# Attention in half-body steps: weighted values and scores of both batches in one block, four PSUM banks in rotation

### Which function is being tuned?

```python
def _attention(x, W_qkv, W_out, b_out):        # 16 heads of 64, T = 128, INNER = 1024
    q, k, v = jnp.split(x @ W_qkv, 3, axis=-1)
    ...
    attn = jnp.einsum('bqhd,bkhd->bhqk', q, k) * scale
    attn = jax.nn.softmax(attn, axis=-1)
    out = jnp.einsum('bhqk,bkhd->bqhd', attn, v).reshape(Bq, Tq, INNER)
    return out @ W_out + b_out
...
x = x + g_msa * _attention(_modulate(_layernorm(x), sh_msa, sc_msa), W_qkv, W_out, b_out)
x = x + g_mlp * _ff(_modulate(_layernorm(x), sh_mlp, sc_mlp), W1, b1, W2, b2)
```

### What does the change do?

A body is now two half-bodies. Each begins with the weighted values of both batches (those of the second half one half-body later than before, so in the next body), followed by the scores of both batches; then come transposes of one batch, projections, transposes of the other batch and more projections. The first value chunk of the second head half is projected in the body that uses it. The four halves of the two working banks serve all uses in turn, by a table with one count of "full" and one of "free" for each. There are a third buffer of probabilities, a second of turned probabilities and two of the turned x; x is turned for the pair after next. One value copy goes from ScalarE to VectorE, which also keeps the low part of the second batch's weighted values until after a row maximum. The label sums move to the next body.

```diff
-    t_ps = [g.bank[2][:, 512 * n:512 * n + 512] for n in range(2)]
-    proj_ps = [g.bank[3][:, 512 * n:512 * n + 512] for n in range(2)]
+    A, B_, C, D_ = range(4)
+    work_ps = [g.bank[2][:, 0:512], g.bank[3][:, 0:512], g.bank[3][:, 512:1024], g.bank[2][:, 512:1024]]
...
+    BODY = (("pv_e0", A), ("pv_e1", D_), ("tp_e00", C), ("tp_e01", A), ("qk0a", B_), ("qk0b", D_), ("tp_e10", C),
+            ("tp_e11", A), ("v1a", B_), ("qk0c", D_), ("out", C), ("qk0d", A),
+            ("pv_o0", B_), ("pv_o1", D_), ("tp_o00", A), ("tp_o01", B_), ("qk1a", C), ("v1b", D_), ("tp_o10", A),
+            ("tp_o11", B_), ("qk1b", C), ("qk1c", D_), ("xt", B_), ("qk1d", A), ("v0a", D_), ("v0b", C))
...
     def tensor(pe):
...
+        def body(s):
+            prev, nxt = step_from(s, -1), step_from(s, 1)
+
+            if more(s, -1):
+                probs_v(prev, 1, 0)
+                probs_v(prev, 1, 1)
+            scores(s, 1, 0)
+            scores(s, 1, 1)
+            turn_p(s, 0, 0)
+            project_qk(s, "qk0a")
+            project_qk(s, "qk0b")
+            turn_p(s, 0, 1)
+            if at(s, 0):
+                pe.wait_ge(g.part_split[5], 1)
+            project_v(s, "v1a")
+            project_qk(s, "qk0c")
+            if more(s, -1):
+                project_out(s, 0)
+                project_out(s, 1)
+            project_qk(s, "qk0d")
+
+            probs_v(s, 0, 0)
+            probs_v(s, 0, 1)
+            scores(nxt, 0, 0)
+            scores(nxt, 0, 1)
+            if more(s, -1):
+                turn_back(s)
+            turn_p(s, 1, 0)
+            project_qk(s, "qk1a")
+            project_v(s, "v1b")
+            turn_p(s, 1, 1)
+            project_qk(s, "qk1b")
+            project_qk(s, "qk1c")
+            if more(s, 2):
+                turn_x(s, "xt", step_from(s, 2))
+            project_qk(s, "qk1d")
+            project_v(s, "v0a")
+            project_v(s, "v0b")
...
     def scalar(act):
...
+            exps(s, 1, 0, 6, 2)
+            save(s, "qk0c")
+            exps(s, 1, 1, 0, 5)
+            save(s, "qk0d")
+            exps(s, 1, 1, 5, 3)
...
+            exps(nxt, 0, 0, 5, 2)
+            save(s, "qk1d")
+            exps(nxt, 0, 0, 7, 1)
+            exps(nxt, 0, 1, 0, 8)
...
     def vector(dve):
...
+            save_oT_high(s, 0, 0)
+            save_oT_low(s, 0, 0)
+            save_oT_high(s, 0, 1)
+            invert_sums(s, 1, 1)
+            row_max(nxt, 0, 0)
+            if more(s, -1):
+                residual(s)
+            save_oT_low(s, 0, 1)
+            save_turned(s, 1, 0)
+            row_max(nxt, 0, 1)
+            save_turned(s, 1, 1)
+            edges.parts["sum_cells"](dve, s.n)
             if at(s, 1):
                 graph.parts["set_constants"](dve)
...
             if more(s, 2):
+                modulate(s, "xt", second)
+            save_v(s, "v0a")
+            invert_sums(nxt, 0, 0)
```

More of the change, by code:

```diff
@@ L390, in attention_phase @@
     shsc = sb("shift_scale", [128, 2, 2])
-    xT_hi = sb("xT_hi", [128, 2 * T], F32R)
-    xT_lo = sb("xT_lo", [128, 2 * T], F32R)
+    xT_hi = [sb(f"xT_hi{n}", [128, 2 * T], F32R) for n in range(2)]
+    xT_lo = [sb(f"xT_lo{n}", [128, 2 * T], F32R) for n in range(2)]
     qk = g.wide[:].rearrange("p (c w b t) -> p c w b t", c=CHUNKS, w=2, b=2)
@@ new lines, in attention_phase, with uses @@
+    LAST_BODY = (("pv_e0", A), ("pv_e1", D_), ("tp_e00", C), ("tp_e01", A), ("v1a", B_), ("v1b", D_), ("tp_e10", C),
+                 ("tp_e11", A), ("out", C), ("pv_o0", B_), ("pv_o1", D_), ("tp_o00", A), ("tp_o01", B_),
+                 ("tp_o10", A), ("tp_o11", B_))
+    AFTER = (("out", C), ("pv_e0", D_), ("pv_e1", A))
+    QK0, QK1 = ("qk0a", "qk0b", "qk0c", "qk0d"), ("qk1a", "qk1b", "qk1c", "qk1d")
+    def uses(n):
+        if n < 0:
+            return PROLOGUE
+        if n == PAIRS:
+            return AFTER
+        if n == PAIRS - 1:
+            return LAST_BODY
+        absent = ("pv_e0", "pv_e1", "out") if n == 0 else ("xt",) if n == PAIRS - 2 else ()
+        return tuple(use for use in BODY if use[0] not in absent)
@@ new lines, in bank_of, with count_to @@
+    def bank_of(s, name):
+        return dict(uses(s.n) if isinstance(s.n, int) else BODY)[name]
+    def count_to(s, name, freed):
+        bank = bank_of(s, name)
+        counted = lambda use: use[1] == bank and not (freed and use[0] in ("xt0", "xt"))
+        if not isinstance(s.n, int):
+            return (s.n - 1) * sum(1 for use in BODY if counted(use)) + count_to(Step(0, 1), name, freed)
+        before = sum(1 for n in range(-1, s.n) for use in uses(n) if counted(use))
+        names = [use[0] for use in uses(s.n)]
+        return before + sum(1 for use in uses(s.n)[:names.index(name) + 1] if counted(use))
@@ L426, in attention_phase @@
     shsc_ready = sem("shsc_ready")
+    xT_modulated = sem("xT_modulated")
     xT_split = sem("xT_split")
     gated = sem("gated")
-    proj_full = [sem(f"proj_full{n}") for n in range(2)]
-    proj_saved = [sem(f"proj_saved{n}") for n in range(2)]
+    bank_full = [sem(f"bank_full{n}") for n in range(4)]
+    bank_free = [sem(f"bank_free{n}") for n in range(4)]
     scores_ready = sem("scores_ready")
@@ L435, in attention_phase @@
     p_ready = sem("p_ready")
[L436 to L471, removed]
-    def run_bodies(eng, body, last_body):
[L474 to L478, removed]
+    def wait_free(eng, s, name):
+        eng.wait_ge(bank_free[bank_of(s, name)], count_to(s, name, True))
@@ new lines, in wait_empty, with wait_full, unit_of, p_of @@
+    def wait_empty(eng, s, name):
+        mine = 0 if name in ("xt0", "xt") else 1
+        zero_wait(eng, bank_free[bank_of(s, name)], count_to(s, name, True) - mine)
+    def wait_full(eng, s, name):
+        eng.wait_ge(bank_full[bank_of(s, name)], count_to(s, name, False))
+    def unit_of(s, half, b):
+        return s.n * 4 + (2 * half + b)
+    def p_of(half, b):
+        return early_p[:, 1] if b else third_p[:] if half else early_p[:, 0]
+    def turn_name(half, b, grp):
+        return f"tp_{'eo'[half]}{b}{grp}"
@@ new lines, in weighted_at, with pair_cols @@
+    def weighted_at(s, half, b):
+        return (step_from(s, 1), f"pv_e{b}") if half else (s, f"pv_o{b}")
+    def pair_cols(s, which):
+        at = bass.ds(s.n * 2, 2) if not isinstance(s.n, int) else slice(2 * s.n, 2 * s.n + 2)
+        return g.modT[:, at, which]
+    LAST = Step((PAIRS - 1) // 2, (PAIRS - 1) % 2)
+    FIRST, BEFORE, DONE = Step(0, 0), Step(-1, 1), Step(PAIRS // 2, 0)
+    def run_bodies(eng, body, last_body):
+        body(Step(0, 0))
+        body(Step(0, 1))
+        with eng.Fori(1, PAIRS // 2 - 1) as r:
+            body(Step(r, 0))
+            body(Step(r, 1))
+        body(Step(PAIRS // 2 - 1, 0))
@@ L479, in run_bodies, with load_x, load_residual @@
         last_body()
[L481 to L485, removed]
+    def load_x(eng, s):
+        eng.dma_start(x_in[:], g.x_p[s.n]).then_inc(x_loaded, 16)
+    def load_residual(eng, s):
+        eng.dma_start(x_res[:], g.x_p[s.n]).then_inc(residual_loaded, 16)
     def sync(sp):
[L488 to L503, removed]
+        def body(s):
+            if more(s, 2):
+                sp.wait_ge(xhat_ready, s.n * 2 + 4)
+                load_x(sp, step_from(s, 2))
+            if more(s, -1):
+                wait_free(sp, s, "out")
+                sp.dma_start(g.x1_p[s.n - 1], x1[:]).then_inc(x1_stored, 16)
+                load_residual(sp, s)
+            if more(s, 1):
+                edges.parts["wait_raw_free"](sp, s.n + 1)
+                edges.parts["load"](sp, s.n + 1)
+        load_x(sp, FIRST)
@@ L594, in project_qk, with project_v @@
-            last.then_inc(proj_full[k % 2], 1)
-        def project_v(i, k, half, b):
-            wait_bank(pe, i, k)
+                last = pe.matmul(dst, g.wq_lo[:, cols], xT_hi[par][:], start=False, stop=True)
+            last.then_inc(bank_full[bank], 1)
+        def project_v(s, name):
+            half, b = int(name[1]), "ab".index(name[2])
+            par = s.par if half else (s.par + 1) % 2
+            wait_empty(pe, s, name)
             cols = slice(2 * INNER + half * 512, 2 * INNER + half * 512 + 512)
@@ new lines, in project_v, with scores @@
+            dst = work_ps[bank]
+            pe.matmul(dst, xT_hi[par][:, toks], g.wq_hi[:, cols], start=True, stop=False)
+            pe.matmul(dst, xT_hi[par][:, toks], g.wq_lo[:, cols], start=False, stop=False)
+            pe.matmul(dst, xT_lo[par][:, toks], g.wq_hi[:, cols], start=False,
+                      stop=True).then_inc(bank_full[bank], 1)
+        def scores(s, half, b):
+            made = step_from(s, -1)
+            for name in ((QK1 if half else QK0)[1:] if b == 0 else ()):
+                wait_free(pe, made, name)
+            zero_wait(pe, exp_done, unit_of(s, half, b) * 8 - 8)
@@ L617, in scores, with turn_p, probs_v @@
                     c = 4 * half + j
```

(254 more changed lines are left out.)

492 lines of the change are left out of this document (139 added, 353 removed).

### Where does the old version spend its time?

One profiled execution on the slowest core, in us unless ns is written; L12 is line 12 of the kernel. 1 busy time (PEld: TensorE's weight loads), 2 busy tenths in 40 slices (PEclk: granted clock), 3 DMA queues, 4 the chain that ended last, 5 costly groups with the idle time before them and its releaser, 6 DMA issues.

```text
span 639.0 us, 17308 instructions
## 1 busy us (share of the span) xinstructions
PE 623.2 (98%) x5570; PEld 539.6 (84%) x5570; DVE 509.3 (80%) x1118; ACT 478.6 (75%) x1721; POOL 288.5 (45%) x353
## 2 busy tenths in 40 slices
PE   8999999999999999999999999889998999999996
PEld 8788888888888898888888888779987888888885
DVE  6889877887878788878787886978866888888876
ACT  4997887877877978778778788768786656565652
POOL 2445253444343443534434524446554345544551
PEclk9999999999999999999999999999999999999999
DMA  7301012011010110110111102023342121222101
GB/s 234 88 21 46 10 48 52 9 45 42 19 45 16 45 45 8 45 47 14 45 28 33 45 1 62 18 60 107 115 125 66 50 69 46 54 66 66 40 26 34
DMA packets 54675, 32.50 MB, mean 51 GB/s; under 512 B 15201, under 2 KB 52465, under 8 KB 54641
## 3 DMA queue, kind: packets, MB, share of 16 engines
q1 hardware_dynamic: 53008, 27.85, 16.0%
q0 software_dynamic: 1632, 4.21, 2.0%
HBM read 25.74 MB, written 6.31 MB: 50 GB/s over the span
## 4 chain that ended last, share of the span: by engine, by line
PE 91%; DVE 6%; ACT 1%; issue 1%; DMA 0%; DVEq 0%; ACTq 0%
PE banks L618 10%; PE banks L644 9%; PE banks L629 8%; PE banks L1924 7%; PE banks L589 7%; PE banks L593 5%; PE banks L590 5%; PE banks L1337 4%; PE banks L602 3%; PE banks L1896 3%; PE banks L1910 3%; PE banks L604 2%; PE banks L603 2%; PE banks L1884 2%; PE banks L664 2%; PE banks L665 2%
## 5 line engine op out<-in xcount | busy, mean ns | idle before, releaser
L536 POOL TENSOR_TENSOR late_blocks<-late_blocks,p_rsum 128x512 f32<-128x512 f32 x128 | 130.5, 1040 | 219.2 <-DVE p_rsum L960 219.2
L832 ACT ACTIVATE late_blocks<-banks,neg_max 128x128 f32<-128x128 f32 x512 | 182.4, 391 | 0.8 <-DVE neg_max L953 0.8
L832 ACT ACTIVATION_READ_ACCUMULATOR late_blocks<-banks,neg_max 128x1 f32 x512 | 119.2, 233 | 0.0
L810 ACT ACTIVATE wide<-banks 128x512 f32<-128x512 f32 x126 | 77.6, 616 | 39.8 <-PE banks L593 34.7
L973 DVE CAST oT_hi<-banks 128x512 fp32r<-128x512 f32 x60 | 41.5, 691 | 62.3 <-PE banks L644 62.3
L589 PE MATMUL banks<-xT_hi,w_qkv_hi 128*128 128x256 f32 x256 | 82.8, 324 | 0.0
L953 DVE TENSOR_REDUCE neg_max<-banks 128x8 f32<-128x1024 f32 x64 | 77.1, 1205 | 2.2 <-PE banks L618 1.0
L618 PE MATMUL banks<-wide 64*128 64x128 f32 x1024 | 74.4, 285 | 0.0
L593 PE MATMUL banks<-xT_hi,w_qkv_lo 128*128 128x256 f32 x256 | 72.1, 282 | 0.0
L590 PE MATMUL banks<-xT_lo,w_qkv_hi 128*128 128x256 f32 x256 | 71.9, 281 | 0.0
L618 PEld LDWEIGHTS banks<-wide 64*128 64x128 f32 x1024 | 62.1, 187 | 10.7 <-issue 7.9
(11 more groups left out here) (171 smaller groups left out, 1554.9 us busy)
## 6 DMA issues: line engine op xcount, KB each, us to landing
early<-in_mask SPq DMA_DIRECT2D x16, 220.0 KB
early<-in_mask SPq DMA_DIRECT2D x80, 44.0 KB
x_in<-in_x SPq DMA_DIRECT2D x16, 128.0 KB, 2.2
x_res<-in_x SPq DMA_DIRECT2D x16, 128.0 KB, 2.2
x_scratch<-x SPq DMA_DIRECT2D x16, 128.0 KB, 1.9
f_x_in<-x_scratch SPq DMA_DIRECT2D x16, 128.0 KB, 2.4
f_x_res<-x_scratch POOLq DMA_DIRECT2D x16, 128.0 KB, 2.9
x_scratch<-f_x POOLq DMA_DIRECT2D x16, 128.0 KB, 2.2
```

What stands on the lines that cost most here:

```text
L536: pool.tensor_tensor(p[:, par, heads, :], p[:, par, heads, :], p_rsum[:, par, heads].unsqueeze(2).broadcast_to([128, 4, T]), ALU.mult).the ...
L810: act.activation(dst, proj_ps[k % 2], ACT.Copy).then_inc(proj_saved[k % 2], 1)
L832: act.activation(p[:, par, m, :], s_ps[par][:, e, j, :], ACT.Exp, bias=neg_max[:, par, 4 * e + j:4 * e + j + 1], accum_out=p_sum[:, par, m ...
```

### How long did it take before?

| what | value |
| --- | --- |
| time, median of 3 runs | 640.35 us (640.12 to 640.5) |
| span of the profiled execution | 639.0 us |
| TensorE matmul busy | 623.2 us (98%) |
| VectorE / ScalarE / GpSimd busy | 509.3 / 478.6 / 288.5 us |
| chain that ended last | PE 91%, DVE 6%, ACT 1% |
| mean of one matmul record: weighted values L644 / scores L618 | 279 / 285 ns |
| granted TensorE clock, every slice | full |

### What did the forecast say?

TensorE bounds the attention loop. Savings of 0.64, 0.5 and 0.1 to 0.3 us, against 0.1 to 0.2 for transposes, net 1.2 us a body, 18 us over 15 bodies: 622.5 us, range 614 to 635.

### What happened to the run time?

Run time went down by 3.6%.

The kernel after takes 617.27 us (616.8 to 617.99) against 640.42 us for the kernel before in the same comparison: a ratio of 0.9637, interval 0.9624 to 0.9651, 23.15 us less. The span of the profiled execution fell from 639.0 to 616.5 us.

What follows compares the result with a forecast made beforehand.

Steps and rivals of the forecast that it cites:

- The main cause: Attention loop: the gain must come from the spacing of TensorE's instructions; net 1.2 us a body, 18 us over 15 bodies.
- waits for banks: Between projections: the four rotating banks should remove part of two small waits, roughly 0.1 to 0.3 us a body.
- Ways in and out of the blocks: Between projections and groups of values or scores: three ways in and out go, 3 x 0.18 = 0.5 us a body.
- block ends: End of each values or scores block: about 0.16 us lost; four go, 4 x 0.16 = 0.64 us a body.
- transposes between the projections: In each body: transposes cut in between projections were charged as a cost of 0.1 to 0.2 us.
- the tail: End of the kernel: expected to be about even, with no gain or loss counted.
- The way to the other side: Late in each half: lockstep waits cost 0.9 us twice a body, more than the saving, for 649 us; slower 0.10.

### Why was the prediction right, and where its terms were off?

The forecast was 622.5 us (614 to 635), from 1.2 us saved in each of 15 bodies (one pass of the attention's loop is a body); the time is 617.27.

- **The main cause, as forecast: TensorE's stream changes its kind of work less often, and no longer waits for banks in every body.** The loop had no idle TensorE in the matmul records before and has none now, and the same 5570 instructions run; the body fell from 25.30 to 23.40 us because the records stand closer. Values and scores of both batches in one block give 0.70 us of it: with the blocks of each half-body put in turns again (values, scores, values, scores), and banks and buffers left as they are in the kernel after, a body took 0.69 us more and the kernel 628.58 us. The Trainium skill (TensorEngine Tiling (Array Packing), Tiling Modes, Key Properties) states that changing the tiling mode drains TensorE; values (128 rows by 64 columns of weights) and scores (64 by 128) are two such modes, and this trace agrees that a change costs time, 0.17 us for each of the four. That it is a drain no run here shows.
- **Ways in and out of the blocks.** Forecast: three groups of blocks fewer in a body, at 0.18 us each. With the blocks in turns and one projection moved between them, which makes one more group, a body took 24.24 us against 24.09, 0.15 us more, once no bank wait hid in it; the projections' own records give 0.17 to 0.19. Three groups are about 0.5 us, as forecast. The forecast priced block ends and these ways as two things, but one count covers both: TensorE changes between its three shapes of weights (128 x 128, 128 x 64, 64 x 128) 14 times in a body before and 6 times after, 10 times with the blocks in turns and 11 with the projection between them. With two bank waits of 0.25 us taken off the 25.30 us, each change is worth 0.15 to 0.18 us in all four bodies.
- **The term that was mis-sized: waits for banks.** The forecast gave the four rotating banks 0.1 to 0.3 us a body. The body before held two waits of about 0.25 us, between projections that had only two half-banks, and after none of this kind comes in every body. Taking one of the two out of the kernel before alone, by a spare half-bank, made the body 0.28 us and the kernel 3.9 us shorter (636.53 us). Two of them are 0.5 us, if the other, which was not taken out by itself, is paid in the same way.
- **A cost that did not come.** The forecast charged 0.1 to 0.2 us for transposes between the projections. The transposes' own share of a body fell by 0.07 us, and the runs of projections that begin after another kind fell from eight to five, by as many as there are groups fewer, so nothing is left for this cost. In place of 1.2 the sum is 0.7 for block ends, 0.5 for ways in and out, 0.5 for banks and about 0.2 spread over the turn back, the transposes and others: 1.9. The 0.2 was not tried by itself.
- **The beginning and the end were not even.** The forecast left the beginning out and called the tail about even. From body 1 to body 14 the loop gained 25.1 us, but up to the feed-forward only 23.25, and 22.5 at the end of the span. At the beginning TensorE now waits 1.8 us for the normalised x, and right after that its granted clock was 0.57 over 4 us. With the first turn of x moved into the first body the clock stayed full, and this saved about 1 us at most (616.13 us), as other waits took the place; the rest of this loss stays open. The later phases took 0.75 us more in the profiled execution, with a granted clock of 0.91 in one stretch of 20 us; why it fell there was not tried.
- **The range held in part by luck.** A gain of 1.9 us in each of 15 bodies would have been 28.5 us, and the time 612 us, outside the range. The gain a body that was put too low and the loss at the beginning and the end that was left out partly cancel.
- **The way to the other side did not open.** Feared were waits of the scores for the last exponentials and of the values for VectorE's copy, at 0.9 us twice a body. Before the scores of one half-body the weight loads stand idle for 0.17 us and the trace names the exponentials; in the other half-body they stand idle as long and it names nothing:

```profile
210.36 1.86 PEld L658 LDWEIGHTS banks<-wide 64*128 64x128 f32 x32 [0.17 <-issue]
222.57 1.86 PEld L658 LDWEIGHTS banks<-wide 64*128 64x128 f32 x32 [0.17 <-ACT late_blocks L844]
```

The scores start 0.98 and 0.97 us after the second block of values, so this wait costs nothing that shows, and one for VectorE's copy of the values does not recur in the loop. How stiff the order is shows in the projection moved between the blocks: there one copy of ScalarE came too late, and this cost 0.38 us a body until ScalarE's order was changed.

### What carries over to other kernels?

When TensorE has no idle records, look at the starts: take the pitch inside a run of equal matmuls, and read what each change to another shape and each wait for a bank adds to it; the idle time before the weight loads names the copy that was waited for. Put work of one shape side by side, across batches if need be, and give eviction more banks than the producer fills while one copy runs; both gains are per period and add up. After such a reordering, look at the first and the last period on their own, since they have other waits than the steady ones.

### What was not expected of the hardware?

A wait of 0.25 us for a bank, repeated each body, does not show as idle time of the matmuls: their records of 0.28 us overlap it, and only the weight load's row has an idle time (0.18 us). The list of the matmuls' waits of the kernel before has no such line, though taking one of them out gave 3.9 us; the list of the weight loads' waits has both, from 60 to 380 us 12 times 0.18 us and 13 times 0.42 us. And moving one projection in the loop brought a bank wait more than twice as dear (0.38 us) as the change of kind that it was meant to show (0.15 us).
